# First softmax group: maxima sent in two halves, its fetch issued a batch earlier

**Profile.** One profiled execution on the slowest core, in us unless ns is written; L12 is line 12 of the kernel. 1 busy time (PEld: TensorE's weight loads), 2 busy tenths in 40 slices (PEclk: granted clock), 3 DMA queues, 4 the chain that ended last, 5 costly groups with the idle time before them and its releaser, 6 DMA issues. The chain is left out here.

```text
span 1711.7 us, 25951 instructions
## 1 busy us (share of the span) xinstructions
PE 1491.7 (87%) x8924; PEld 995.9 (58%) x8924; DVE 1019.1 (60%) x1829; ACT 744.2 (43%) x1771; POOL 323.0 (19%) x399
## 2 busy tenths in 40 slices
PE   6999999999998368489999999994968779999993
PEld 5677777777777234134444444441326667888882
DVE  6536436437523288666767767763505657558776
ACT  3512412412410244036676666763754333555543
POOL 3100100100100243100000000000005577405336
PEclk9999999999998689579999999996988879999997
DMA  4000100100100355652432433463025413535434
GB/s 138 25 25 1 49 25 0 49 25 0 50 1 0 108 199 227 151 167 65 95 92 69 107 76 81 101 231 84 14 85 187 166 59 130 169 104 168 138 95 133
DMA packets 101542, 157.95 MB, mean 92 GB/s; under 512 B 14348, under 2 KB 76172, under 8 KB 97852
## 3 DMA queue, kind: packets, MB, share of 16 engines
q1 hardware_dynamic: 95148, 139.75, 27.3%
q0 software_dynamic: 6144, 16.79, 3.1%
q10 hardware_dynamic: 144, 0.02, 0.0%
HBM read 89.97 MB, written 66.06 MB: 91 GB/s over the span
## 5 line engine op out<-in xcount | busy, mean ns | idle before, releaser
L1047 DVE TENSOR_REDUCE sm_mx<-sm_psMax 128x2 f32<-128x1024 f32 (+3 forms) x384 | 353.5, 954 | 173.8 <-PE sm_psMax L1141 90.1
L1104 ACT ACTIVATE pt<-sm_psS 128x512 f32<-128x512 f32 (+3 forms) x768 | 328.0, 494 | 187.2 <-PE sm_psS L1198 146.0
L1195 PE MATMUL sm_psS<-sm_qs,sm_ks 99*128 99x512 bf16 (+3 forms) x768 | 213.3, 333 | 33.6 <-DMA sm_qs<-sm_mt 30.2
L1138 PE MATMUL sm_psMax<-sm_ks,sm_qs 96*128 96x512 bf16 (+3 forms) x768 | 216.1, 345 | 25.8 <-DMA sm_vp<-v_rows 20.5
L1195 PEld LDWEIGHTS sm_psS<-sm_qs,sm_ks 99*128 99x128 bf16 x768 | 69.2, 98 | 202.5 <-ACT pt L1104 127.0
L1179 PE MATMUL sm_psO<-pt,sm_vp 128*32 128x512 f32 (+3 forms) x1536 | 163.7, 499 | 0.4 <-ACT sm_yb L1086 0.4
L1138 PEld LDWEIGHTS sm_psMax<-sm_ks,sm_qs 96*128 96x128 bf16 x768 | 73.1, 101 | 83.4 <-issue 26.5
L515 PE MATMUL psX<-kx,qf 128*128 128x256 f32 x512 | 116.4, 390 | 0.0
L463 PE MATMUL psX<-xs,kf 128*128 128x257 f32 x512 | 115.9, 380 | 0.0
L515 PEld LDWEIGHTS psX<-kx,qf 128*128 128x128 f32 x512 | 100.2, 196 | 15.1
L1141 PE MATMUL sm_psMax<-sm_mask,sm_ident 128*128 128x128 bf16 x512 | 107.6, 229 | 0.0
(11 more groups left out here) (265 smaller groups left out, 2843.4 us busy)
## 6 DMA issues: line engine op xcount, KB each, us to landing
x_slots<-sm_clear SPq DMA_DIRECT2D x2, 4864.0 KB, 24.6
ex_xg<-x_slots SPq DMA_DIRECT2D x76, 128.0 KB, 2.1
y_slots<-ex_y_rows SPq DMA_DIRECT2D x76, 128.0 KB
v_rows<-lp_vs SPq DMA_DIRECT2D x4, 2048.0 KB, 11.2
sm_vp<-v_rows SPq DMA_DIRECT2D x16, 512.0 KB
y_cols<-sm_yb SPq DMA_DIRECT2D x32, 256.0 KB, 3.5
rt_yT<-y_cols SPq DMA_DIRECT2D x8, 1024.0 KB, 6.7
k_parts<-lp_part SPq DMA_DIRECT2D x24, 256.0 KB, 2.4
```

The lines of the kernel that those rows point to most:

```text
L1047: dve.tensor_reduce(mx[par][:, part, i, 2 * jj:2 * jj + 2], psA[u % 2][:, :, 0:w], AX.X, ALU.max).then_inc(max_used, 1)
L1104: nc.scalar.activation(pt[:, k % 3, j, 0:n], psB[(k * GH + j) % 3][:, 0:n], ACT.Exp).then_inc(e_ready, 1)
L1138: last = pe.matmul(psA[u % 2][:, a, 0:w], q[0:QK_ROWS, j, i * P:(i + 1) * P], kk[0:QK_ROWS, j, part * HALF:part * HALF + w], start=True, s ...
L1195: done = pe.matmul(psB[(k * GH + j) % 3][:, 0:n], ks[g][:, j, i * P:(i + 1) * P], qs[g][:, j, q0:q0 + n], start=True, stop=not diagonal)
```

**Old kernel.**

| what | value |
|---|---|
| median of 3 runs | 1713.02 us (1711.16 to 1715.92) |
| the profiled execution's own time | 1713.39 us |
| its span in the trace | 1711.7 us |
| mean granted TensorE clock | 0.927 of full speed |
| TensorE busy | 1491.7 us, 87% of the span |
| VectorE busy | 1019.1 us, 60% |
| ScalarE busy | 744.2 us, 43% |

**Computes.**

```python
k = (kv_lat @ W_ku).reshape(B, S, NH, HH)
q = (q_lat @ W_qu).reshape(B, S, NH, HH)
v = (kv_lat @ W_vu).reshape(B, S, NH, HD)
...
kk = jnp.concatenate([k, k_rope], axis=-1)
qq = jnp.concatenate([q, q_rope], axis=-1)
scores = jnp.einsum('bqhd,bkhd->bhqk', qq, kk) * scale
scores = jnp.where(causal[None, None], scores, jnp.finfo(scores.dtype).min)
probs = jax.nn.softmax(scores, axis=-1)
y = jnp.einsum('bhqk,bkhd->bqhd', probs, v).reshape(B, S, H)
```

**Patch.** SyncE's early part is cut in three: group 0's fetch goes behind the stores of the second batch, group 1's and the rows of ones behind those of the third, group 2's behind those of the fourth. Group 0's maxima are negated, split, transposed, copied and sent in two halves, for queries 0 to 511 and for the rest, each half in four DMAs (one for each head) where there were three for all; TensorE transposes the first half ahead of the 13th unit, and the score steps wait for the halves at steps 0 and 4. In all groups the units of later groups go behind the first and third scores of a step, where they stood behind the second and fourth.

```diff
--- before.py
+++ after.py
@@ -626,9 +626,11 @@
         for j in range(4):
             sp.wait_ge(part_out[j], PARTS + 1)
         sp.wait_ge(v_out, DMA + 1)
+        early(sp, 0)
         batch(B - 2, True)
-        early(sp)
+        early(sp, 1)
         batch(B - 1, True)
+        early(sp, 2)
         for j in range(4):
             sp.wait_ge(part_out[j], B * PARTS + 1)
         sp.wait_ge(v_out, B * DMA + 1)
@@ -873,6 +875,8 @@
     UN, SN = len(Y_UNITS), len(Y_STEPS)
     EN = SN * GH
     LOAD = 7 * DMA
+    FIRST_UNITS = sum(1 for i, jj, part in Y_UNITS if i < ST // 2)
+    MCOLS = GH * ST // 2
 
     def at(b, g, per, n):
 
@@ -910,7 +914,7 @@
     psM = psA[0]
 
     load_in = [sem(f"load_in{i}") for i in range(NG)]
-    m_in = sem("m_in")
+    m_in, m_half_in = sem("m_in"), sem("m_half_in")
     clear_ready, cleared = sem("clear_ready"), sem("cleared")
     y_out = [sem(f"y_out{i}") for i in range(2)]
     const_ready, ones_ready = sem("const3_ready"), sem("ones_ready")
@@ -921,12 +925,12 @@
     y_turn = sem("y_turn")
     pv_done, y_copied = sem("pv_done"), sem("y_copied")
 
-    def load_first(sp):
-        sp.wait_ge(const_ready, 8)
-        for i in range(NG):
-            sp.dma_start(ks[i][QK_ROWS:ROWS], ones[:].unsqueeze(1).broadcast_to([ROWS - QK_ROWS, GH, S])).then_inc(ones_ready, DMA)
-        for g in range(3):
-            load(sp, 0, g)
+    def load_first(sp, g):
+        load(sp, 0, g)
+        if g == 1:
+            sp.wait_ge(const_ready, 10)
+            for i in range(NG):
+                sp.dma_start(ks[i][QK_ROWS:ROWS], ones[:].unsqueeze(1).broadcast_to([ROWS - QK_ROWS, GH, S])).then_inc(ones_ready, DMA)
 
     def load(sp, b, g):
 
@@ -953,7 +957,7 @@
 
         def store_maxima(b, g):
 
-            sp.wait_ge(mt_copied, at(b, g, 1, 2))
+            sp.wait_ge(mt_copied, at(b, g, 1, 3))
             dst, src = qs[(g + 1) % NG], mt[(g + 1) % 2]
             for part in range(3):
                 sp.dma_start(dst[QK_ROWS + part:QK_ROWS + part + 1].rearrange("p h (i t) -> p (h i) t", t=P),
@@ -1004,25 +1008,38 @@
                            pattern=[[1, P]], channel_multiplier=-1).then_inc(const_ready, 1)
 
         pool.memset(ones[:], 1.0).then_inc(const_ready, 1)
+        for i in range(2):
+            pool.memset(nb[i][:], 0.0).then_inc(const_ready, 1)
 
     def gpsimd(pool):
         def negate(b, g, par):
 
             def done(n):
-                return at(b, g, 5, n)
+                return at(b, g, 5, 5 + n)
             pool.wait_ge(mx_ready, at(b, g, 1, 1))
-            pool.tensor_tensor(neg[par][:].rearrange("p (j i) -> p j i", j=GH), zero[:].rearrange("p (j i) -> p j i", j=GH),
-                               mx[par][:, 0].rearrange("p i j -> p j i"), ALU.subtract).then_inc(neg_step, 1)
-            pool.wait_ge(neg_step, done(1))
-            pool.tensor_tensor(nb[par][:, HI], neg[par][:], zero[:], ALU.add).then_inc(neg_step, 1)
-            pool.wait_ge(neg_step, done(2))
-            pool.tensor_tensor(rem[par][:], neg[par][:], nb[par][:, HI], ALU.subtract).then_inc(neg_step, 1)
-            pool.wait_ge(neg_step, done(3))
-            pool.tensor_tensor(nb[par][:, MID], rem[par][:], zero[:], ALU.add).then_inc(neg_step, 1)
-            pool.wait_ge(neg_step, done(4))
-            pool.tensor_tensor(nb[par][:, LO], rem[par][:], nb[par][:, MID], ALU.subtract).then_inc(neg_step, 1)
-
-        negate(0, 0, 0)
+            out = [nb[par][:, c].rearrange("p (j i) -> p j i", j=GH) for c in range(3)]
+            parts(par, slice(0, GH * ST), slice(0, ST), out, neg_step, done)
+
+        def parts(par, cols, tiles, out, step, done):
+
+            def by_head(t):
+                return t[:, cols].rearrange("p (j i) -> p j i", j=GH)
+            minus, rest, none = by_head(neg[par]), by_head(rem[par]), by_head(zero)
+            pool.tensor_tensor(minus, none, mx[par][:, 0, tiles].rearrange("p i j -> p j i"), ALU.subtract).then_inc(step, 1)
+            pool.wait_ge(step, done(1))
+            pool.tensor_tensor(out[HI], minus, none, ALU.add).then_inc(step, 1)
+            pool.wait_ge(step, done(2))
+            pool.tensor_tensor(rest, minus, out[HI], ALU.subtract).then_inc(step, 1)
+            pool.wait_ge(step, done(3))
+            pool.tensor_tensor(out[MID], rest, none, ALU.add).then_inc(step, 1)
+            pool.wait_ge(step, done(4))
+            pool.tensor_tensor(out[LO], rest, out[MID], ALU.subtract).then_inc(step, 1)
+
+        first_parts = nb[0][:].rearrange("p c n -> p (c n)").rearrange("p (x j c i) -> p x c j i", x=2, j=GH, c=3)
+        pool.wait_ge(max_used, FIRST_UNITS + 2)
+        parts(0, slice(0, MCOLS), slice(0, ST // 2), [first_parts[:, 0, c] for c in range(3)], neg_step, lambda n: n)
+        pool.wait_ge(mx_ready, 1)
+        parts(0, slice(MCOLS, GH * ST), slice(ST // 2, ST), [first_parts[:, 1, c] for c in range(3)], neg_step, lambda n: 5 + n)
 
         def group(b, g, last):
             if not (last and g == NG - 1):
@@ -1041,7 +1058,7 @@
             g, par = g, g % 2
             i, jj, part = Y_UNITS[u]
             if u == 0 and not (isinstance(b, int) and b == 0 and g < 2):
-                dve.wait_ge(neg_step, at(b, g - 2, 5, 1))
+                dve.wait_ge(neg_step, at(b, g - 2, 5, 6))
             w = P * (i + 1) - HALF * part if part == i // 4 else HALF
             dve.wait_ge(max_ready, at(b, g, UN, u + 1))
             dve.tensor_reduce(mx[par][:, part, i, 2 * jj:2 * jj + 2], psA[u % 2][:, :, 0:w],
@@ -1077,7 +1094,7 @@
         def copy_maxima(b, g):
 
             par = (g + 1) % 2
-            act.wait_ge(mt_ready, at(b, g, 1, 2))
+            act.wait_ge(mt_ready, at(b, g, 1, 3))
             nc.scalar.copy(mt[par][:], psM[0:QK_ROWS, 0, 0:P]).then_inc(mt_copied, 1)
 
         def copy_y(b, g, qh):
@@ -1085,11 +1102,20 @@
             act.wait_ge(y_out[qh], at(b, g, DMA, 1))
             nc.scalar.copy(yb[qh][:], psO[:]).then_inc(y_copied, 1)
 
+        def send_first(half, src, landed):
+
+            tiles = slice(half * HALF, half * HALF + HALF)
+            for j in range(GH):
+                at = (half * GH + j) * 12
+                act.dma_start(qs[0][QK_ROWS:ROWS, j, tiles], src[at:at + 12, :]).then_inc(landed, DMA)
+
+        act.wait_ge(mt_ready, 1)
+        nc.scalar.copy(mt[1][:], psM[0:QK_ROWS, 0, 0:P]).then_inc(mt_copied, 1)
+        act.wait_ge(mt_copied, 1)
+        send_first(0, mt[1], m_half_in)
         copy_maxima(0, -1)
-        act.wait_ge(mt_copied, 1)
-        for part in range(3):
-            act.dma_start(qs[0][QK_ROWS + part:QK_ROWS + part + 1].rearrange("p h (i t) -> p (h i) t", t=P),
-                          mt[0][part * 32:(part + 1) * 32, :]).then_inc(m_in, DMA)
+        act.wait_ge(mt_copied, 2)
+        send_first(1, mt[0], m_in)
 
         def group(b, g, first, last):
             for k, (qh, i) in enumerate(Y_STEPS):
@@ -1118,7 +1144,7 @@
 
     def tensor(pe):
         pe.sem_inc(pv_done, 3)
-        pe.wait_ge(const_ready, 7)
+        pe.wait_ge(const_ready, 10)
         pe.wait_ge(latent.act_rel, 5 * B)
 
         def unit(b, g, u):
@@ -1132,7 +1158,9 @@
             q, kk = qs[g % NG], ks[g % NG]
             pe.wait_ge(max_used, at(b, g, UN, u + 1))
             if u == (4 if b == 0 and g == 1 else 6) and not (b == 0 and g == 0):
-                pe.wait_ge(mt_copied, at(b, g - 2, 1, 2))
+                pe.wait_ge(mt_copied, at(b, g - 2, 1, 3))
+            if u == FIRST_UNITS + 4 and b == 0 and g == 0:
+                pe.wait_ge(mt_copied, 1)
             for a in range(2):
                 j = 2 * jj + a
                 last = pe.matmul(psA[u % 2][:, a, 0:w], q[0:QK_ROWS, j, i * P:(i + 1) * P],
@@ -1144,9 +1172,8 @@
         def transpose_maxima(b, g, last=False):
 
             par = (g + 1) % 2
-            pe.wait_ge(neg_step, at(b, g, 5, 10))
-            if not (isinstance(b, int) and b == 0 and g == -1):
-                pe.wait_ge(mt_copied, at(b, g, 1, 1))
+            pe.wait_ge(neg_step, at(b, g, 5, 15))
+            pe.wait_ge(mt_copied, at(b, g, 1, 2))
 
             if g < 0:
                 pe.wait_ge(max_used, at(b, 1, UN, 5))
@@ -1159,6 +1186,11 @@
                       start=True, stop=True).then_inc(mt_ready, 1)
 
         for u in range(UN):
+            if u == FIRST_UNITS + 4:
+                pe.wait_ge(neg_step, 5)
+                pe.wait_ge(max_used, FIRST_UNITS + 5)
+                pe.matmul(psM[0:QK_ROWS, 0, 0:P], nb[0][:].rearrange("p c n -> p (c n)"), ident[:],
+                          start=True, stop=True).then_inc(mt_ready, 1)
             unit(0, 0, u)
         for u in range(8):
             if u == 4:
@@ -1184,8 +1216,10 @@
             for k, (qh, i) in enumerate(Y_STEPS):
                 q0 = max(HALF * qh, P * i)
                 n = HALF * (qh + 1) - q0
-                if k == 0:
-                    pe.wait_ge(m_in, at(b, g, 3 * DMA, 3 * DMA))
+                if first and g == 0 and k == 0:
```

(5 more changed lines are left out.)

**Estimate beforehand.** The prediction took the handover from the projections to the first softmax group as the bound. Its terms, -9.6 - 5.35 + 1 = -14 us, turned 1713 into 1699 us, range 1692 to 1707.

**Effect.** Faster: a run takes 1.3% less time than it did.

The kernel after takes 1689.62 us (median of 4 runs, 1689.02 to 1695.68) against 1712.09 us before (4 runs, 1707.71 to 1715.92); the ratio is 0.9874, 95% interval 0.9845 to 0.9904. The predicted 1699 us and its range from 1692 us lie above the measured median: the direction was right, and the gain of 22.5 us was 1.6 times the 14 us forecast.

The account below looks back on a forecast made before the run.

Parts of the forecast that it names:

- two gains at the handover to the first softmax group: Between projections and first scores: minus 9.6 us from group 0's earlier fetch, minus 5.35 us from sending its maxima in halves.
- an added cost of 1 us: Group 0's units: one more transpose in their middle, with its copy, adds 1 us of VectorE idleness.
- the units' new place between the scores: Score steps: units after first and third scores move nothing, as TensorE waits 0.5 us in all for ScalarE in the steady stretch.
- the fetch that no longer ends VectorE's wait: Handover: group 0's fetch issued about 650.6 us, not some 680, starts the reductions at about 697.4, minus 9.6 us.
- The wait of 5.35 us for the maxima: Before first scores: it goes, as the first half leaves during group 0's units and the second is needed at the fifth step.
- TensorE would compute two units while VectorE finished: End of projections: with group 0 fetched early, TensorE computes two units meanwhile, so reductions start at about 697.4 us.
- The feared late stores: Projections: early fetch over 20 us holds second-last batch's stores, last batch waits 15 us: about 1714 us; no separate chance given.
- TensorE's granted clock: TensorE's clock could rise sooner or later than now, worth a few us either way; not in the sum.

**Why the prediction was wrong.**

The prediction had two gains at the handover to the first softmax group, an added cost of 1 us, and nothing from the units' new place between the scores: 1713 - 14 = 1699 us. Measured were 1689.6 us, 22.5 us less than before. This gain has two causes: the handover, with 14.4 us by the traces and as forecast, and the units' new place, put at nothing, with 8 to 9 us.

**The handover: right, and to size.** The first scores came 14.4 us earlier (744.99 to 730.58 us). 9.55 us of that is the fetch that no longer ends VectorE's wait (reductions at 697.43 for 706.98 us; 9.6 were forecast). The wait of 5.35 us for the maxima is gone, since only the first half, sent at 708.71 us, must be back by 730.58 us. The transpose in the middle of the units makes VectorE wait 1.16 us where it waited 0.43: 0.7 us for the 1 us put down, and 0.5 us in the sum, as the time from the first reduction to the first score fell by 4.86 us (38.01 to 33.15). With the units' place alone put back in the changed kernel, so that only the handover differs from before, the kernel took 1697.24 us, against 1714.93 us for the kernel before on the same chip; 2.1 us of that lie ahead of the handover, where the projections ended sooner in its trace. The forecast of 1699 us was in effect this kernel's.

**The step that failed: "the units' new place between the scores ... should move nothing: in the steady stretch TensorE waits 0.5 us in all for ScalarE".** A unit is the work for two heads' maxima of one tile of queries; the change put it behind the first and third scores of each of a group's steps (0 to 11). This shortens a group from 31.12 to 30.47 us. Put alone into the kernel before, it took 1702.85 us against 1714.93 (ratio 0.9930, 0.9913 to 0.9946), and the part from the first scores to the next stage fell from 524.06 to 515.79 us. This is the main cause of the gain beyond the forecast: 8.3 us with the new place put alone into the kernel before, 9.3 us with it taken out of the changed kernel, by the traces.

Its mechanism is two waits of TensorE. The transpose of the maxima at the end of step 8 writes the PSUM buffer of that step's first unit and waits for VectorE to reduce it; with the unit one score earlier the wait shrinks from 0.37 to 0.09 us behind the last instruction. With the new place in step 8 alone the period was 30.85 us, 0.28 us shorter. In steps 6 and 7, where the units are short, the fourth score waited for the exponential of the first, whose buffer it reuses; with a unit in between it does not. With the new place in these two steps alone the period was 30.84 us, again 0.28 us shorter. The remaining 0.1 us of the 0.66, by the trace 0.05 us in each of two other steps, was not tried by itself, and its cause stays open.

The row that was read, TensorE's score matmuls waiting for ScalarE, could not show them. A score of 512 columns is reported as 0.38 us long, yet the next instruction starts 0.22 us behind it; a wait of up to 0.16 us lies under the reported end and counts as no idle time. The fourth score's 0.19 us showed as two matmuls in 0.79 us in place of 0.59, and in the idle time of the weight load in front of it (0.36 us, for ScalarE). The transpose's wait is no wait of a score at all; its trace stood elsewhere in the same view, as 5.1 us of idle time in front of 13 of the transpose's weight loads, put down to "issue" and not to VectorE (2.1 us in front of 12 after). The Trainium skill says in "Perfetto Trace Analysis", section "Tensor Engine Instruction (MATMUL, LD_WEIGHTS)", that the profiler works out a matmul's end from its size and a delay for SBUF and does not observe it. The trace agrees, with the 0.38 us beside the 0.22. Even the sum of the score weight loads' waits for ScalarE would not have told: it is 102.1 us before and 104.1 after over 440 us. What told was the period of the repeating group.

**Other steps.** That TensorE would compute two units while VectorE finished did not happen: TensorE began at 696.81 us, as VectorE's own program releases the two PSUM buffers (its line 1055) only behind its projections. It cost nothing, since the reductions still followed 0.1 us behind VectorE's last projection: the forecast start of 697.4 us was met by another route than the one given. The feared late stores did not come either: the projections end at the same time. And TensorE's granted clock, left open at a few us, seems to have given some 0.6 us. It stood at 0.50 of full speed (1.2 GHz) between 700 and 720 us, with TensorE 84% busy there, and a pair of the units' 512-column matmuls took 1.06 us. The first pair at 0.60 us stood 2.4 us behind the first score (at 733.02 us); before, it stood 5.6 us behind it (at 750.61). From the first score to SyncE's first sending of maxima the kernel needed 26.94 us with the new handover and the old units' place, against 27.53 before; that this 0.6 us is the clock's was not shown by a run of its own.

**What the fetch's gain was made of.** In SyncE's queue of the kernel before, four small transfers of constants, the rows of ones, stood ahead of group 0's fetch. With them merely put behind two fetches, TensorE's wait fell from 20.48 to 17.30 us (1709.55 us, ratio 0.9975, 0.9963 to 0.9988). The fetch took as long as before and was only issued 3.11 us earlier. So some 3.2 of the 9.55 us were those rows, which the prediction had not seen, and the rest goes to the earlier place. With the fetches behind the third batch again, and all else changed, VectorE idled 5.58 us in front of its first reduction and the kernel took 1700.15 us.

**What to carry to other kernels.**

In a pipelined loop that TensorE fills, measure the period of the repeating group and place independent matmuls where they stand ahead of the instruction that waits, not behind it; an idle time near zero on TensorE does not mean that an order cannot gain. Ask of a diff which of its lines run once and which run in every group: here the lines for the first group were worth 14.4 us, and one that moved a few matmuls 0.66 us in each of eleven groups in a row, 8 to 9 us in all. Small transfers at the head of a queue are worth moving behind the one that somebody waits for.

**What the runs showed of the hardware.**

Four transfers of three partitions each, 24 KB apiece, held up the fetch behind them in SyncE's queue: their issue took 3.20 us, and with them behind two fetches the first fetch was issued 3.11 us earlier and TensorE began 3.10 us earlier. The table of stretches from 680 to 682 us, first of the kernel before, then of the one with these rows behind two fetches (the last two columns are the DMA engines' mean busy share and GB/s):

```profile
680.00:682.00 2.00, 1.71 (x8) 1.15 (x7) 2.00 (x2) 0.98 (x2) 0.00 (x0) 1.00 0.17 25
```

```profile
680.00:682.00 2.00, 1.79 (x8) 1.23 (x7) 2.00 (x2) 0.90 (x1) 0.00 (x0) 1.00 0.86 180
```

The engines were busy by 0.17 at 25 GB/s while the rows of ones moved, and by 0.86 at 180 GB/s with the fetch in their place. The Trainium skill states in "DMA: Bandwidth & Descriptors", section "Why a DMA increments its semaphore by 16 and not by 1", that a transfer goes to the largest number of engines, up to 16, that divides the size of the slowest dimension on both sides; by that three partitions get 3 of 16 engines, an estimate of a 0.19 share at most. The trace's 0.17 agrees.
